# Where the output and value weights are rounded in a mixture-of-experts attention kernel

### Which function is being tuned?

```python
B, S, D = 2, 1024, 256; H, E, P, K = 8, 8, 128, 2      # as the inputs are drawn here
q = einsum('bsd,hpd->bhsp', x, q_w);  k = einsum('bsd,hpd->bhsp', x, k_w)
xv = einsum('bsd,hedp->bshep', x, v_w)                 # all eight value experts
v = einsum('bshep,bshe->bhsp', xv, gate_v)             # gates: top 2 of 8, else zero
att = softmax(einsum('bhqp,bhkp->bhqk', q, k) * SCALE)
ctx = einsum('bhqk,bhkp->bqhp', att, v)
out = einsum('bshep,hepd->bsd', ctx[:, :, :, None, :] * gate_o[..., None], o_w)
x = x + out                                            # then an adapter and a feed-forward block
```

### What was edited?

Value pieces: five instead of four, tiles 4 and 5 now each split alone, after the exponentials of tiles 4 and 5 on ScalarE. `round_o` moves from units 4 to 7 of the turn part into the value part, one piece after the exponentials of tiles 1 to 4. `round_v` moves from units 4 to 7 to units 8, 10, 13 and 14. `round_qk` moves from unit 10 into the mix part, behind the second group. GpSimd splits the output weights ahead of the first gather instead of behind it. At head 0, which has no groups, the second half of the rows is turned inside the next project part, in another bank. The registers with the experts of all ten groups of head 7 are loaded ahead of the turn part, and the last gather is issued ahead of the first merge.

```diff
-        PIECES = [slice(0, GT), slice(GT, TB - 2), slice(TB - 2, TB - 1), slice(TB - 1, TB)]
+        PIECES = [slice(0, GT)] + [slice(t, t + 1) for t in range(GT, TB)]
...
+        def rows_follow(h, b):
+
+            return 0 <= h < SH and not groups(h, b)
...
-        ROUND_FROM = 4
+        ROUND_V = {8: 0, 10: 1, 13: 2, 14: 3}
...
@@ gpsimd @@
+                        if b == 0 and h > 0:
+                            split_o_lo(h - 1)
                         if h > 1:
                             gather(h - 2, b, 0)
                         if b == 1:
                             split_next(h)
-                        elif h > 0:
-                            split_o_lo(h - 1)
...
-                pool.wait_ge(gathered2[0], 16 * TB * (H - 1))
-                merge_outputs(0)
                 gather(H - 2, 1, 1)
-                pool.wait_ge(gathered2[1], 16 * TB * (H - 1))
-                merge_outputs(1)
+                for b in range(B):
+                    pool.wait_ge(gathered2[b], 16 * TB * (H - 1))
+                    merge_outputs(b)
...
@@ tensor @@
+                        elif i == 2 and rows_follow(*divmod(p - 1, B)):
+                            rows_turn(*divmod(p - 1, B), 1)
...
                             experts = experts_of(mine[:NGB2])
+                            if len(mine) > NGB2:
+                                experts += experts_of(mine[NGB2:])
...
-                            if k == NGB2:
-                                experts = experts_of(mine[NGB2:])
                             mix(h, b, k, G, experts)
...
-                        if not mine and h < SH:
-                            rows_turn(h, b, 1)
...
@@ scalar, value part @@
                             if t == GT - 1:
                                 split_values(h, b, 0)
-                            if t == TB - 3:
+                            if t == GT:
                                 split_values(h, b, 1)
+                            if t == GT + 1:
+                                split_values(h, b, 2)
+                            if 0 < t <= PC:
+                                if (h, b) == (H - 1, 1):
+                                    round_o(h, t - 1)
+                                elif b == 0 and h > 0:
+                                    round_o(h - 1, t - 1)
...
@@ scalar, turn part @@
-                            if u - ROUND_FROM in range(PC):
-                                if h == H - 1:
-                                    round_o(h - 1 + b, u - ROUND_FROM)
-                                elif b == 1:
-                                    round_v(h + 1, u - ROUND_FROM)
-                                elif h > 0:
-                                    round_o(h - 1, u - ROUND_FROM)
-                            if u == ROUND_FROM + PC + 2 and b == 1 and h < H - 1:
-                                round_qk(h + 1)
+                            if b == 1 and h < H - 1 and u in ROUND_V:
+                                round_v(h + 1, ROUND_V[u])
...
@@ scalar, mix part @@
                             mixed(k, G)
                             if k + 2 < len(mine):
                                 sort_split(mine[k + 2])
+                            if k == 1 and b == 1:
+                                round_qk(h + 1)
+                        if (h, b) == (0, 1):
+                            round_qk(1)
```

More of the change, by code:

```diff
@@ L737, in sort_bank, with rows_bank @@
             return bank_of(turn, 0) if k == 2 else bank_of(pair[1], k)
-        def rows_bank(g):
-            return bank_of(pair[0], 0) if g == 0 else bank_of(turn, 1)
+        def rows_bank(h, b, g):
+            if g == 0:
+                return bank_of(pair[0], 0)
+            return bank_of(turn, 1) if groups(h, b) else bank_of(ctxp, 0)
         def mix_banks(k):
@@ L953, in project @@
                         elif i == 1:
-                            need(pe, rows_done, 4 * min(p, B * SH))
+                            need(pe, rows_done, 4 * min(p, B * SH) - (2 if rows_follow(*divmod(p - 1, B)) else 0))
+                        elif i == 2 and rows_follow(*divmod(p - 1, B)):
+                            rows_turn(*divmod(p - 1, B), 1)
                         m = 0
@@ L993, in scores @@
                         need(pe, mix_low, groups_before(h, b))
+                        need(pe, rows_done, 4 * min(p, B * SH))
                         if (h, b) == (H - 1, 1):
@@ L1058, in rows_turn @@
                     for j in range(GT):
-                        last = nc.tensor.transpose(rows_bank(g)[:, j * P:(j + 1) * P],
+                        last = nc.tensor.transpose(rows_bank(h, b, g)[:, j * P:(j + 1) * P],
                                                    ctxT[:, (g * GT + j) * P:(g * GT + j + 1) * P], ident[:, :])
@@ L1094, in mix @@
                             j = half * (GS // 2) + i
-                            e = experts[k % NGB2 * GS + j]
+                            e = experts[k * GS + j]
                             tokens = slice(j * P, (j + 1) * P)
@@ L1294, in _ @@
                             if u == LAG + 1:
-                                split_values(h, b, 2)
-                            if u - ROUND_FROM in range(PC):
-                                if h == H - 1:
-                                    round_o(h - 1 + b, u - ROUND_FROM)
-                                elif b == 1:
-                                    round_v(h + 1, u - ROUND_FROM)
-                                elif h > 0:
-                                    round_o(h - 1, u - ROUND_FROM)
-                            if u == ROUND_FROM + PC + 2 and b == 1 and h < H - 1:
-                                round_qk(h + 1)
+                                split_values(h, b, 3)
+                            if b == 1 and h < H - 1 and u in ROUND_V:
+                                round_v(h + 1, ROUND_V[u])
                             if u == TB:
-                                split_values(h, b, 3)
+                                split_values(h, b, 4)
                             if mine and u in EARLY:
@@ L1331, in project @@
                                                        op0=ALU.mult, op1=ALU.subtract).then_inc(turn_done, 1)
+                        if i == 1 and rows_follow(*divmod(h * B + b - 1, B)):
+                            scaled_rows(*divmod(h * B + b - 1, B), 1)
                 def values(h, b, t, steps=range(ADDS)):
@@ L1405, in scaled_rows @@
                         nc.vector.tensor_tensor(rows[:, tiles, s, :],
-                                                rows_bank(g).rearrange("p (t n) -> p t n", n=P),
+                                                rows_bank(h, b, g).rearrange("p (t n) -> p t n", n=P),
                                                 gate_rows[:, s, tiles].unsqueeze(2).to_broadcast([P, GT, P]),
@@ L1459, in _ @@
                                 split_values(h, b, 0)
-                            if (kind, t) == ("scores", TB - 2):
+                            if (kind, t) == ("scores", GT + 1):
                                 split_values(h, b, 1)
+                            if (kind, t) == ("scores", TB - 1):
+                                split_values(h, b, 2)
                         for u in range(TU):
@@ L1489, in _ @@
                                 scaled_rows(h, b, 1)
-                        if not mine and h < SH:
-                            scaled_rows(h, b, 1)
                 for i in range(1, 2 * NT):
```

### What did one profiled run look like?

How to read it: one execution, slowest core, us unless ns; L and a number is a source line. 1 busy time by engine, 2 the same in 40 slices (tenths; PEclk the granted TensorE clock), 3 DMA queues, 4 the chain that set the end, 5 groups by cost and what they waited for, 6 DMA issues and landing times. The chain is left out here.

```text
span 1413.7 us, 19835 instructions
## 1 busy us (share of the span) xinstructions
PE 1308.1 (93%) x6922; PEld 1087.6 (77%) x6922; DVE 986.0 (70%) x1997; ACT 676.1 (48%) x1337; POOL 753.7 (53%) x631
## 2 busy tenths in 40 slices
PE   8149999999999999999999999999999899659898
PEld 7138787888888888888888888888888887557788
DVE  4967676767676777777676767676868577469852
ACT  4004363636364646454555545454646445235442
POOL 3400414223666677566757685767486887853400
PEclk9669999999999999999999999999999999877999
DMA  6232011221554456354726372637263953220000
GB/s 171 63 105 81 31 38 53 78 95 59 151 125 107 101 139 165 67 132 107 190 42 170 70 196 36 178 62 201 38 168 83 269 83 62 30 71 1 16 16 31
DMA packets 166373, 137.14 MB, mean 97 GB/s; under 512 B 12644, under 2 KB 161412, under 8 KB 166276
## 3 DMA queue, kind: packets, MB, share of 16 engines
q1 hardware_dynamic: 126852, 91.81, 21.1%
q0 software_dynamic: 39424, 44.07, 17.5%
HBM read 74.98 MB, written 60.82 MB: 96 GB/s over the span
## 5 line engine op out<-in xcount | busy, mean ns | idle before, releaser
L901 POOL DMA_INDIRECT acc<-out_sorted,slot x224 | 347.9, 1553 | 66.4 <-issue 63.8
L1343 DVE SCALAR_TENSOR_TENSOR part_v<-pair,gates_v,part_v 128x128 f32<-128x128 f32 x768 | 216.8, 343 | 140.8 <-ACT part_v L1191 140.8
L887 POOL DMA_INDIRECT ctx_sorted<-rows,slot x224 | 218.3, 975 | 152.7 <-DVE rows L1405 87.1
L1191 ACT ACTIVATE part_v<-pair,gates_v 128x128 f32<-128x128 f32 x256 | 81.8, 364 | 280.5 <-PE pair L980 280.5
L1369 DVE TENSOR_TENSOR attnT_lo<-turn,attnT_hi 128x512 fp32r<-128x512 f32 x256 | 174.3, 688 | 59.4 <-ACT attnT_hi L1215 57.6
L1215 ACT ACTIVATE attnT_hi<-turn 128x512 fp32r<-128x512 f32 x256 | 151.6, 599 | 76.6 <-PE turn L1023 74.1
L980 PE MATMUL pair<-wv_lo,yT_hi 128*128 128x512 f32 x512 | 162.3, 398 | 0.0
L980 PE MATMUL pair<-wv_hi,yT_hi 128*128 128x512 f32 x512 | 161.9, 397 | 0.0
L980 PE MATMUL pair<-wv_hi,yT_lo 128*128 128x512 f32 x512 | 161.0, 395 | 0.0
L1023 PEld LDWEIGHTS turn<-ident,attn 128*128 128x128 f32 x1024 | 124.3, 140 | 47.1 <-DVE attnT_lo L1369 19.6
L1023 PE MATMUL turn<-ident,attn 128*128 128x128 f32 x1024 | 152.3, 274 | 6.7 <-DVE attnT_lo L1369 5.8
(11 more groups left out here) (287 smaller groups left out, 2937.8 us busy)
## 6 DMA issues: line engine op xcount, KB each, us to landing
out_sorted<-attn SPq DMA_DIRECT2D x70, 512.0 KB, 5.7
sorted_ctx<-ctx_sorted SPq DMA_DIRECT2D x70, 256.0 KB, 4.1
raw<-in_L_ffn_v_w_dram SPq DMA_DIRECT2D x16, 512.0 KB, 5.4
raw<-in_L_ffn_o_w_dram SPq DMA_DIRECT2D x8, 1024.0 KB, 9.5
ctx_sorted<-zeros SPq DMA_DIRECT2D x2, 2560.0 KB, 12.9
ctx_sorted<-rows,slot POOLq DMA_INDIRECT x224
acc<-out_sorted,slot POOLq DMA_INDIRECT x224, 3.8
acc<-in_x_dram SPq DMA_DIRECT2D x4, 512.0 KB, 5.2
```

What stands on the lines that cost most here:

```text
L887: nc.gpsimd.indirect_dma_start(out=ctx_sorted[h % 2], out_offset=bass.IndirectOffsetOnAxis(ap=slot[:, s, h, b * TB + t:b * TB + t + 1], ax ...
L901: nc.gpsimd.indirect_dma_start(out=acc[:, n, :], out_offset=None, in_=out_sorted[h % 2], in_offset=bass.IndirectOffsetOnAxis(ap=slot[:, s, ...
L1191: nc.scalar.activation(part_v[:, n % RING, e, :], value_banks(t)[:, e * P:(e + 1) * P], ACT.Copy, scale=gates_v[:, n, h, e:e + 1]).then_in ...
L1343: ins = nc.vector.scalar_tensor_tensor(out=part_v[:, n % RING, j, :], in0=value_banks(t)[:, e * P:(e + 1) * P], scalar=gates_v[:, n, h, e: ...
```

### What were the times without the change?

| | |
|---|---|
| time, median of 3 runs (lowest to highest) | 1420.09 us (1414.88 to 1422.22) |
| profiled execution, its own time | 1415.45 us |
| its span | 1413.7 us |
| TensorE busy with matmuls | 1308.1 us, 93% |
| VectorE, ScalarE, GpSimd busy | 70%, 48%, 53% |
| load of one head's output weights (1024 KB), issue to landing | 9.5 us |
| GpSimd's low part of one output piece, `wo_lo`, mean | 1302 ns |
| ScalarE's `attnT_hi`, mean; VectorE's `attnT_lo`, mean | 599 ns; 688 ns |

### Faster or slower?

Slower: a run takes 0.68% more time than it did.

The changed kernel takes 1427.70 us (median of ten runs, 1422.94 to 1431.35) against 1418.44 us (ten runs, 1414.41 to 1422.22): a ratio of 1.0068, with a 95% interval of 1.0051 to 1.0084. It is slower, where faster was forecast.

A forecast was written before the change was run, and what follows sets the result against it. TensorE was taken to bound the kernel where the change acts; about 7 us at batch 0 and 2 us at batch 1, in sum about 9 us off 1420, gave 1411 us, range 1402 to 1421 us.

The forecast's parts named there:

- The turn part's loss: Turn part: TensorE waits behind weight roundings, about 0.85 us each; regained at batch 0 of 7 heads and head 7's second batch, about 7 us.
- the eighth 0.85 us: Head 7's second batch: one more turn part loss of 0.85 us regained, beside those of 7 heads at batch 0.
- Batch 1: Turn parts of batch 1: roundings only move to later units; a third of the loss back, 0.3 us times 6, about 2 us.
- ScalarE in the value part: Value part: ScalarE idles 2.46 us per tile against a rounding of about 0.6 us; weights land at 640, first rounding about 648.
- GpSimd's subtraction, the step that failed: Turn part: VectorE's val_lo took 1.14 us beside GpSimd's first subtraction; no cost was given for subtractions in the value part.
- The small terms: Extra value pieces, turned rows and expert registers change little; query and key split behind head 0 gives some gain back, unsized.
- The forecast's way to end slower: Late round_qk delays projections some 2 us times 7; VectorE, slowed by GpSimd in the value part, eats the gain: 1432 us; slower 0.09.

### Why was the prediction wrong?

The main cause: the rounding of the query and key weights was moved behind the second group of the mix part, and that made the kernel 0.68% slower (1427.70 against 1418.44 us, ratio 1.0068, interval 1.0051 to 1.0084). With that rounding alone put back, the kernel took 1408.06 us, 0.9932 (0.9907 to 0.9956) of the time before; with the value weights' roundings alone put back, it stayed at 1428.84 us, 1.0092 (1.0060 to 1.0124); with both put back, so that only the output weights' move is left, it took 1403.69 us, 0.9906 (0.9881 to 0.9931). GpSimd works through its queue in order, and a gather and a scatter stand behind the query and key subtraction. They came 13 us later, so GpSimd reached the output weights' four subtractions when all were already rounded, ran them in a row for 5.0 us, and VectorE's addition of two SBUF tensors took 5.60 us instead of 0.28, once at each of heads 3 to 7. TensorE idled 2.8 us each time and at two heads also ran at half clock for about 3 us: 16.0 us in all in the profiled execution. A second, smaller cost of the same rounding is direct: at head 1 the projection waited 2.54 us for it and then ran at the half clock. Putting that rounding back shortened the trace by 21.6 us, 15.7 of them in the turn parts of batch 0 at heads 3 to 7 and 5.0 at head 1.

Point by point:

- The turn part's loss. The prediction put a loss of 0.85 us on each turn part (the 16 units in which the attention is transposed and multiplied with the values) with output roundings and expected it back at batch 0. Heads 1 and 2 gave back 0.83 and 0.90 us. With the value, query and key roundings put back, every head from 1 to 7 did, between 0.81 and 0.94 us. This step was right in mechanism and size at these seven; the eighth 0.85 us, expected at head 7's second batch, did not come (20.65 us to the start of the output part, 20.40 before), as a run of four subtractions stood there too.
- Batch 1. The prediction expected 0.3 us of each turn part there from later value roundings; 0.37 came. That is right, but the move cost more elsewhere than it gave: with the query and key rounding already put back, putting the value roundings back too brought the kernel from 1408.06 to 1403.69 us.
- ScalarE in the value part. The prediction argued that it is idle 2.46 us per tile there and can take the roundings, and that the raw weights land in time. The value part measured 30.63 us as before, in every stage. Right, but it asked only about ScalarE and the load.
- GpSimd's subtraction, the step that failed. The prediction's sum weighed ScalarE's half of the weight split (2.46 us idle per tile against a rounding of 0.6) and put GpSimd's half, the subtractions, at nothing in their new place. They cost 16.0 us there. It used a `val_lo` of 1.14 us beside GpSimd's work as a cost of the place that the pieces leave, and did not ask what stands beside them where they go: one addition per tile of the same kind, whose result TensorE needs. Nor did it put GpSimd on the clock: the rounding's new place sets when its queue gets on, and this decides whether four subtractions come one by one or in a row.
- The small terms. The query and key split behind head 0 was to give "some" of the gain back, without a size: it is the 5.0 us at head 1, more than half of the 9 us of gain that the sum came to. The rows turned later were to change little: with the value, query and key roundings put back, head 0's two turn parts took 21.57 and 22.55 us instead of 22.84 and 23.82, a gain of 2.5 us.
- The forecast's way to end slower. It named the late query and key rounding, by the next head's projection waiting some 2 us at every head boundary, and a VectorE slowed by GpSimd that only eats the gain. The wait was seen once, at head 1, for 2.54 us; at the other heads the project parts stayed at 5.6 us. The right two parts were named with the wrong weight: the delay went through GpSimd's queue into the value part. That its 1432 us lies near the measured 1427.70 is luck.

What the runs do not show: the traces are one execution each, and the half clock was seen at two of the five heads, so how much of the ten runs' spread it makes is open. What lets VectorE in between two subtractions that follow one another without idle time is open too; the last section has the case.

The Trainium skill has a rule for this, "SBUF — State Buffer", section "SBUF: two separate sides": VectorE and GpSimd share a pair of ports under an exclusive lock, which a VectorE operation with two SBUF inputs needs against a GpSimd operation that reads SBUF, and which is held "for the whole instruction". The traces agree that the addition is fully blocked; but it waited 5.60 us, a run of four subtractions of about 1.25 us each, and not one.

### What carries over to other kernels?

When a piece of work moves, move every engine's half of it on paper: who runs the second half, what stands ahead of it in that engine's queue, and what it will stand beside. A change that delays one instruction of an in-order queue delays all behind it, and work that was paced by its producer may then come as one run. Keep GpSimd's SBUF operations apart, and away from VectorE operations with two SBUF inputs that the bounding engine waits for: here, over five heads, the same four subtractions cost the turn parts 20.5 us when they ran in a row and 10.9 us with gathers in between, both against the kernel with the query, key and value roundings put back, in which they came about 4 us apart (sums of 132.4, 122.8 and 111.9 us).

### What did the runs show of the hardware?

- A VectorE operation on two SBUF tensors waited for a whole run of GpSimd subtractions: 5.60 us beside four (5.00 us), 3.17 us for a `val_lo` of 0.69 beside three (3.79 us), 1.90 us beside one that was followed by a gather's issue. But that a run has no idle time in it is not all: in the kernel before, a `val_lo` took 1.14 us, to the end of the first of four subtractions (5.26 us together), though the second followed at once. The second's rounding had ended at 467.79 us, 0.26 us before the first subtraction did; in the run of three the third's rounding had ended 0.88 us before the second subtraction did, and in the run of four all roundings had ended 1.1 us before the first began. No run here tries what decides it.

```profile
467.06 1.14 DVE L1358 TENSOR_TENSOR val_lo<-val,val_hi 128x128 fp32r<-128x128 f32 x1
...
468.01 1.33 POOL L910 TENSOR_TENSOR wv_lo<-raw,wv_hi 128x512 fp32r<-128x512 f32 x1
```

- The issue of a gather or scatter by GpSimd did not block it: at 516.03 us in the changed kernel the addition took 0.28 us, while a scatter was issued from 515.86 to 516.83. Of the 128 additions 81 lay beside such issues alone, and none of them took over 0.32 us. Yet each of the five that waited has a record that starts 0.43 to 0.44 us ahead of the first subtraction's (524.39 and 524.83 us), during a scatter's issue, so the records do not tell who asked first.
- An idle stretch of 2.8 us on TensorE was followed by the half clock at heads 3 and 4 and not at heads 5 to 7, with the same instructions before it. At head 1 a wait of 2.54 us was followed by it too (0.50 from 216 to 221 us), and the same wait was not in the run with only the value weights' roundings put back (1.00).
